# Attention probabilities transposed on VectorE in 32x32 squares and regrouped through DRAM, instead of on TensorE

**Profile.** The page is one execution under the profiler, slowest core; times in us unless marked ns, Lnnn a source line. Parts: engine busy times, 40 slices in busy tenths (PEclk is TensorE's granted clock), DMA queues, the critical chain, the costliest instruction groups (busy, mean ns, idle before and its releaser), DMA issues.

```text
span 674.4 us, 10282 instructions
## 1 busy us (share of the span) xinstructions
PE 661.1 (98%) x3312; PEld 556.6 (83%) x3312; DVE 398.3 (59%) x861; ACT 406.2 (60%) x1265; POOL 461.2 (68%) x436
## 2 busy tenths in 40 slices
PE   8999999999999999999999999999999999988997
PEld 7788888888888888888888888888888888877775
DVE  6665535555556565655555565656566655678751
ACT  3446535766666676667676766666777666565410
POOL 5578834868686868686858686868797776766410
PEclk9999999999999999999999999999999999999999
DMA  7557554311121212121121202120213111000012
GB/s 268 176 179 241 192 190 158 106 48 63 48 63 47 64 48 72 54 63 59 52 79 33 79 31 79 33 79 32 94 52 105 58 49 48 20 2 1 0 48 78
DMA packets 40181, 53.79 MB, mean 80 GB/s; under 512 B 3392, under 2 KB 20544, under 8 KB 40128
## 3 DMA queue, kind: packets, MB, share of 16 engines
q1 hardware_dynamic: 40128, 53.13, 24.4%
HBM read 38.44 MB, written 14.68 MB: 79 GB/s over the span
## 4 chain that ended last, share of the span: by engine, by line
PE 92%; DVE 3%; POOL 2%; ACT 2%; issue 0%; POOLq 0%; DVEq 0%
PE sc L540 9%; PE pj L452 9%; PE ob L453 9%; PE ob L452 9%; PE ob L454 9%; PE pj L454 9%; PE pj L453 9%; PE pv L452 5%; PE pv L454 5%; PE pv L453 5%; PE tl L552 4%; PE tu L453 1%; PE tu L452 1%; PE tu L454 1%; PE tl L452 1%; PE tl L453 1%
## 5 line engine op out<-in xcount | busy, mean ns | idle before, releaser
L763 ACT ACTIVATE probs<-sc,row_min 128x32 f32<-128x32 f32 (+1 forms) x352 | 114.3, 342 | 67.4 <-DVE row_min L1079 67.4
L905 POOL TENSOR_TENSOR probs<-probs,inv_sum 128x256 f32<-128x256 f32 x64 | 39.3, 615 | 120.6 <-DVE inv_sum L1086 120.5
L452 PE MATMUL pj<-xT_hi,wq_hi 128*128 128x512 f32 x256 | 106.6, 416 | 0.0
L454 PE MATMUL pj<-xT_hi,wq_lo 128*128 128x512 f32 x256 | 100.2, 391 | 0.0
L453 PE MATMUL pj<-xT_lo,wq_hi 128*128 128x512 f32 x256 | 99.9, 390 | 0.0
L899 POOL TENSOR_TENSOR rope_sin<-rope_sin,sin_sb 128x512 f32<-128x512 f32 x64 | 83.3, 1302 | 23.8 <-ACT rope_sin L701 23.8
L701 ACT ACTIVATE oT<-pv 128x512 fp32r<-128x512 f32 x64 | 38.1, 596 | 99.5 <-PE pv L454 99.4
L701 ACT ACTIVATE rope_sin<-pj 64x512 f32<-64x512 f32 x128 | 76.0, 594 | 7.0 <-PE pj L454 4.8
L1055 DVE TENSOR_TENSOR pj<-pj,cos_sb 128x512 f32<-128x512 f32 x64 | 44.8, 700 | 57.4 <-ACT rope_sin L701 57.4
L452 PE MATMUL ob<-wo_hi,oT 128*128 128x512 f32 x192 | 75.2, 392 | 1.0 <-DVE oT L1094 1.0
L454 PE MATMUL ob<-wo_hi,oT 128*128 128x512 f32 x192 | 74.8, 389 | 0.0
(11 more groups left out here) (238 smaller groups left out, 1604.1 us busy)
## 6 DMA issues: line engine op xcount, KB each, us to landing
raw<-in_wq SPq DMA_DIRECT2D x32, 256.0 KB, 2.6
v_sb<-values SPq DMA_DIRECT2D x32, 256.0 KB, 3.6
raw<-in_wo SPq DMA_DIRECT2D x32, 256.0 KB, 2.7
values<-pT SPq DMA_DIRECT2D x10, 512.0 KB, 4.8
keys<-k_stage SPq DMA_DIRECT2D x16, 256.0 KB, 2.5
k_sb<-keys SPq DMA_DIRECT2D x16, 256.0 KB, 3.0
values<-stage SPq DMA_DIRECT2D x6, 512.0 KB, 3.6
resid<-in_x SPq DMA_DIRECT2D x8, 256.0 KB, 5.5
```

The source lines that it names most:

```text
L452: nc.tensor.matmul(dst, lhs[0], rhs[0], start=start, stop=False)
L454: return nc.tensor.matmul(dst, lhs[1], rhs[0], start=False, stop=stop)
L763: last = nc.scalar.activation(to, of, ACT.Exp, bias=low, scale=-1.0, accum_out=row_sum[:, i, m, n:n + 1])
```

**Timings so far.**

| what | us |
|---|---|
| median of three runs | 676.5 (675.44 to 676.64) |
| the profiled execution's own time | 676.15 |
| its span | 674.4 |
| PE busy | 661.1 (98%) |
| POOL busy | 461.2 (68%) |
| ACT busy | 406.2 (60%) |
| DVE busy | 398.3 (59%) |

**Computes.**

```python
# x: 2 x 512 x 512; 32 query heads, 8 key/value heads, head dim 128, window of 128 keys
x = x + attn(layernorm(x))
x = x + ffn(layernorm(x))

def attn(x):
    q, k, v = rope(x @ wq), rope(x @ wk), x @ wv
    allowed = (j <= i) & (j > i - 128)
    p = softmax(where(allowed, q @ k.T * sm_scale, lowest), axis=-1)
    return (p @ v) @ wo

def ffn(x):                      # 8 experts of rank 16, gated
    base = x @ W_base.T + b_base
    w = normalised(relu(softmax(x @ W_gate.T) - threshold(x)))
    return base + 2.0 * sum_e w_e * (x @ A_e.T) @ B_e.T
```

**Modification.** Each strip's probabilities are laid out in four squares of 32 columns. ScalarE normalises all four strips (before, two of them were GpSimd's). One VectorE instruction transposes all 32x32 squares of the block into `squares`; one transfer stores them to DRAM and four transfers load them back with keys on the partitions (`zT`), from which the high and low parts are split. The product with the values runs one slot later and uses two PSUM banks in turn. The orders of work on all engines, the tail, and the last product of the feed-forward part (one fp32 product before, three fp32r passes after) change with it.

```diff
-TAIL = 5
+TAIL = 6
...
-        probs = sb("probs", [P, QB, PER_GROUP, P])
+        work = sb("work", [P, QB, SEQ])
...
+        hT_hi, hT_lo, up_hi, up_lo = zT_hi, zT_lo, own_hi, own_lo
...
+            return tu_bank if at % 2 and at < LAST_TWO else pv_bank
...
+        probs = work[:, 0:2, :].rearrange("p b (c m n) -> p b c m n", c=QB, m=QB)
+        squares = work[:, 2, :]
+        zT = work[:, 3, :]
         def strip(at, m):
-            return probs[:, at % QB, m, :]
-        def two_strips(at, m):
-            return probs[:, at % QB, m:m + 2, :]
+            return probs[:, at % 2, :, m, :]
...
+        squares_dram = nc.dram_tensor("squares_moved", (2, P, QB, P), F32, kind="Internal").ap()
...
+            def store_squares(at):
+                sp.wait_ge(squares_ready, at + 1)
+                sp.dma_start(squares_dram[at % 2].rearrange("p c n -> p (c n)"), squares).then_inc(squares_out, 16)
+            def load_squares(at):
+                sp.wait_ge(squares_out, 16 * (at + 1))
+                wait(sp, zT_lo_ready, at)
+                for c in range(QB):
+                    sp.dma_start(zT[c * STRIP:(c + 1) * STRIP, :].rearrange("n (h q) -> n h q", h=PER_GROUP),
+                                 squares_dram[at % 2][:, c, :].rearrange("(h n) q -> n h q", h=PER_GROUP)).then_inc(zT_in, 16)
...
+                if tick - TICKS > LAG:
+                    load_squares(tick - TICKS - LAG - 1)
+                split = weights_at(tick) if tick < TICKS else weights_at(tick - 1) if tick > TICKS else []
+                for at in split:
...
+                if s >= LAG:
+                    store_squares(s - LAG)
+            for at in range(SLOTS - LAG, SLOTS):
+                load_squares(at - 1)
+                store_squares(at)
+            load_squares(SLOTS - 1)
...
-            def transpose_probs(at):
-                pe.wait_ge(probs_a_ready, at + 1)
-                pe.wait_ge(probs_b_ready, at + 1)
-                wait(pe, zT_lo_ready, at)
-                if at == 0:
-                    pe.wait_ge(item_taken, len(ITEMS) - 3)
-                for m in range(QB):
-                    mm = nc.tensor.transpose(tl_bank[:, tok(m)], strip(at, m), eye_sb[:, :])
-                mm.then_inc(zT_done, 1)
             def probs_v(at):
                 w, i = divmod(at, QB)
                 v = v_sb[:, w % 2, :, max(i - 1, 0), :]
-                wait(pe, oT_lo_ready, at)
+                wait(pe, oT_lo_ready, at if at >= LAST_TWO else at - 1)
                 if at == 0:
                     pe.wait_ge(item_taken, len(ITEMS) - 1)
                 pe.wait_ge(v_in[w % 2], 32 * (w // 2 + 1))
                 pe.wait_ge(zT_lo_ready, at + 1)
-                mm = three(pv_bank[:, :], (v[:, 0, :], v[:, 1, :]), (zT_hi, zT_lo), True, i == 0)
+                mm = three(values_bank(at)[:, :], (v[:, 0, :], v[:, 1, :]), (zT_hi, zT_lo), True, i == 0)
                 if i:
                     vd = vd_sb[:, w % 2, :, i - 1, :]
                     pe.wait_ge(vd_lo_ready, w + 1)
                     pe.wait_ge(own_ready, upper_before(at + 1))
-                    mm = three(pv_bank[:, :], (vd[:, 0, :], vd[:, 1, :]), (own_hi, own_lo), False, True)
+                    mm = three(values_bank(at)[:, :], (vd[:, 0, :], vd[:, 1, :]), (own_hi, own_lo), False, True)
                 mm.then_inc(pv_done, 1)
...
+                    mm = nc.tensor.transpose(pj_bank[0][:, tok(c)], normed_y(b)[:, tok(c)], eye_sb[:, :])
...
-                nc.tensor.matmul(ffn_bank[b][:, :], lora_hT[:, b % QB, :], bl_sb, start=False,
-                                 stop=True).then_inc(ffn_done, 1)
+                three(ffn_bank[b][:, :], (hT_hi[:, tok(b % QB)], hT_lo[:, tok(b % QB)]), (up_hi, up_lo), False, True)                    .then_inc(ffn_done, 1)
...
             for s in range(SLOTS + TAIL):
-                if s == SLOTS:
-                    down_and_gate(0)
-                if LAG < s <= SLOTS + LAG:
-                    transpose_probs(s - LAG - 1)
                 if LAG <= s < SLOTS + LAG:
                     scores(s - LAG)
                 if s + 1 < SLOTS:
                     project_head(s + 1)
                 for n in items_at(TICKS + s):
                     project_item(n)
-                if SLOTS < s < SLOTS + 4:
-                    down_and_gate(s - SLOTS)
                 if s == SLOTS + 4:
+                    base(2)
+                if 5 <= s < SLOTS + 5:
+                    probs_v(s - 5)
+                if s == SLOTS + 1:
                     base(0)
-                if s >= 5:
-                    out_projection(s - 5)
-                if 4 <= s < SLOTS + 4:
-                    probs_v(s - 4)
-                if SLOTS - 2 <= s < SLOTS + 4:
-                    transpose_y(s - SLOTS + 2)
-            transpose_y(6)
-            base(1)
-            base(2)
+                if s == SLOTS + 2:
+                    base(1)
+                if s == SLOTS + 3:
+                    down_and_gate(0)
+                    down_and_gate(1)
+                if s == SLOTS + 4:
+                    down_and_gate(2)
+                if s == SLOTS + 5:
+                    down_and_gate(3)
+                if s >= 6:
+                    out_projection(s - 6)
+                if s >= SLOTS - 1:
+                    transpose_y(s - SLOTS + 1)
+            base(3)
             transpose_lora(0)
+            for b in range(QB, BLOCKS - 1):
+                down_and_gate(b)
             transpose_y(7)
-            for b in range(QB, BLOCKS):
-                down_and_gate(b)
-            for b in range(3):
+            for b in range(QB):
                 lora(b)
-            base(3)
-            lora(3)
+            down_and_gate(7)
             base(4)
             base(5)
             transpose_lora(1)
...
+                src = src.rearrange("p (c n) -> p c n", c=QB)
                 if i == 0 or m == 0:
                     parts = [(dst, src)]
-                elif m == 2:
-                    parts = [(dst.rearrange("p (a n) -> p a n", a=2)[:, ::-1, :], src.rearrange("p (a n) -> p a n", a=2))]
                 else:
-                    parts = [(dst[:, m * STRIP:P], src[:, 0:P - m * STRIP]), (dst[:, 0:m * STRIP], src[:, P - m * STRIP:P])]
+                    parts = [(dst[:, m:QB, :], src[:, 0:QB - m, :]), (dst[:, 0:m, :], src[:, QB - m:QB, :])]
...
             def normalise(at):
                 act.wait_ge(inv_ready, at + 1)
-                for m in range(2):
+                for m in range(QB):
                     e = strip(at, m)
                     last = nc.scalar.activation(e, e, ACT.Copy, scale=inv_sum[:, at % QB, m:m + 1])
-                last.then_inc(probs_a_ready, 1)
+                last.then_inc(probs_ready, 1)
             def zT_split(at):
-                act.wait_ge(zT_done, at + 1)
+                act.wait_ge(zT_in, 16 * QB * (at + 1))
                 wait(act, pv_done, at)
                 if at == 0:
                     act.wait_ge(v_out[1], 16 * (2 * BLOCKS // VS))
-                copy(by_head(zT_hi), from_strips(tl_bank)).then_inc(zT_hi_ready, 1)
+                copy(zT_hi, zT).then_inc(zT_hi_ready, 1)
...
             for s in range(SLOTS + TAIL):
-                if s >= 5:
-                    o_split(s - 5)
-                if LAG < s <= SLOTS + LAG:
-                    zT_split(s - LAG - 1)
-                if s % PER_GROUP == 0 and 0 < s <= SLOTS:
-                    vd_split(s // PER_GROUP - 1)
                 if s:
                     for n in items_at(TICKS + s - 1):
                         take_item(n)
-                for at in weights_at(TICKS + s):
-                    weight_split(at)
-                if SLOTS - 1 <= s:
-                    y_split(s - SLOTS + 1)
-                if s == SLOTS + 4:
-                    gate_exp(0)
+                if SLOTS <= s:
+                    y_split(s - SLOTS)
                 if LAG <= s < SLOTS + LAG:
                     exp_pair(s - LAG, 0)
                     exp_pair(s - LAG, 1)
-                if s + 1 < SLOTS:
+                if s + 1 < SLOTS and last_head(s + 1):
                     swap(s + 1)
                 if LAG <= s < SLOTS + LAG:
                     normalise(s - LAG)
+                if s + 1 < SLOTS and not last_head(s + 1):
+                    swap(s + 1)
+                if LAG < s <= SLOTS + LAG:
+                    zT_split(s - LAG - 1)
+                if 5 <= s < SLOTS + 5:
+                    o_split(s - 5)
+                for at in weights_at(TICKS + s):
+                    weight_split(at)
+                if s % PER_GROUP == 0 and 0 < s <= SLOTS:
+                    vd_split(s // PER_GROUP - 1)
+            up_split()
+            gate_exp(0)
             y_split(6)
+            lora_copy(0)
             y_split(7)
-            lora_copy(0)
             gate_exp(1)
...
-            def normalise(at):
-                pool.wait_ge(inv_ready, at + 1)
-                e = two_strips(at, 2)
```

(209 more changed lines are left out.)

12 lines of the change are left out of this document (4 added, 8 removed).

**After the run.** Run time went down by 1.0%.

The changed kernel takes 669.1 us (median of four runs, 667.46 to 669.42) against 676.5 us before: a ratio of 0.9896, with a 95% interval of 0.9877 to 0.9915. It is faster by 1.0%, 7.4 us, where 24.5 us were forecast, and it lies just above the forecast range of 643 to 669. Taken with a margin of 2%, this is the outcome "the same", to which the prediction gave 0.03.

What follows compares the result with a forecast made beforehand. The prediction took TensorE to bound the kernel where the change acts. Transposes, late DRAM transfers, the end and the last product gave 676.5 - 27.5 + 2 + 2 - 1 = 652 us, 8 times in 10 between 643 and 669.

Steps and rivals of the forecast that it cites:

- the 27.5 us that the transposes were worth: TensorE, whole run: four transposes fewer in each of 64 slots, 0.43 us each, all of it on the path.
- four transposes cost 0.43 us of each: TensorE, every slot (one head-block): without the four transposes the slot goes from 8.16 to 7.73 us.
- ScalarE follows: ScalarE, every slot: 5.3 us plus 0.70 for two normalisations and about 0.35 for exponentials, 6.4 of 7.73 us.
- VectorE only gains a transpose of 0.7 us: VectorE, every slot: one added transpose, estimated at 0.7 us like its other passes over 512 columns.
- The road through DRAM just fits: Store and load of squares: 6.1 us plus perhaps 2 us of issue against one slot more; 2 us allowed per run.
- The end of the run costs 2 us: Tail: the last heads arrive later, base products fill most of that, and 2 us are charged.
- the last product gives 1 us back: Last product in three passes: worth under 2 us, entered in the sum as 1 us less.
- The strongest counter-case: ScalarE's new work and landing waits set the slot at 8.5 us, 0.34 us more: 698 us; slower given 0.11.

**Why the prediction missed.**

The main cause of the small gain is the order of work on VectorE. In every fourth slot TensorE waits for the rotated queries of a unit's last head, whose two last steps VectorE does only after the transpose of the squares, which waits for ScalarE's normalisation. The slot is 8.85 us long instead of 7.90 us. 0.74 us of the difference are the order inside the slot: after the projection of that head, ScalarE's swap and normalisation and VectorE's transpose and rotation follow one another for 4.6 us. 0.21 us come from the slot ahead, in which ScalarE stands behind VectorE's low part. In 14 slots the 0.95 us are 13.3 us of the 27.5 us that the transposes were worth. With nothing changed but the order, so that the rotation stands ahead of the transpose in that slot, the kernel took 656.1 us instead of 669.1 us.

Point by point:

- TensorE bounds the slots, and four transposes cost 0.43 us of each: right. The slots that TensorE still bounds went from 8.36 to 7.90 us and from 7.67 to 7.22 us.
- ScalarE follows, because 6.4 us of work fit into a slot of 7.73 us: this is the step that failed. The sum of its work was about right: ScalarE is busy for 318.6 of the 400 us between 150 and 550 us, 6.3 us of a slot. But the room in an average slot was taken for proof. The work is handed between ScalarE and VectorE in a fixed order, and in every fourth slot that chain reaches TensorE 0.95 us late. With two of the four strips normalised on GpSimd again the kernel took 655.9 us: that slot became 8.05 us, as the normalisation on the chain got 0.59 us shorter and ScalarE lost its delay from the slot ahead. With that and the reordering together it took 651.6 us, so the two are cures of one wait and do not add up.
- VectorE only gains a transpose of 0.7 us: the transpose was right at 711 ns, but the low part of the transposed block was taken to stay as it was. It went from 682 to 1076 ns on average, and to about 1.2 us where it lies on the chain. With it computed for half of the columns the kernel took 664.2 us, and the long slot 8.64 us: no shorter low part could give more than these 0.21 us there.
- The road through DRAM just fits: right. With loads of older squares, which need wait for no store, the kernel took 668.3 us. But it is close to being a limit: ScalarE waited 1.2 us for landings between 140 and 560 us in the changed kernel, and 5.0 us once both cures, the reordering and the two strips on GpSimd, had made the slots shorter.
- The end of the run costs 2 us and the last product gives 1 us back: the two together cost more than that; from the scores of block 60 to the end of the span it is 79.1 us before and 82.3 us after. This stretch holds several changes, and the last product in three passes wasn't measured alone.
- The start was left out of the sum. TensorE is idle for 6.1 us between 100 and 150 us, where it never was before. The profile names the same rotation (3.0 us) and the low part and own part of the transposed block (1.4 us each); with both cures together 3.1 us of idle time stay there. With loads of older squares it is 6.1 us as well, so the road through DRAM does not hold it. What does was not tested by itself. Idle time there can cost more than itself: in the profiled execution with the reordering alone, after two waits of 1.4 us, the granted clock was 0.52 from 132 to 136 us and 0.63 from 136 to 140 us, partly at 1.2 instead of 2.4 GHz, and 15 products took 6.2 us instead of 3.5.

The strongest counter-case, in which ScalarE sets the slot at 8.5 us, did not come true either: three of four slots got shorter, and ScalarE still waited for VectorE's row minima 51 times, 61.3 us in all, between 140 and 560 us. Its load mattered only as a part of the chain.

Why the low part got slower can be read from its 64 durations. Before, with its block in PSUM, it took 680 to 693 ns, whether GpSimd was busy or not. After, it took 681 to 683 ns all 14 times that GpSimd was idle throughout, and 1.19 to 1.24 us in 41 of the 48 times that GpSimd was at work as it began. The Trainium skill states in SBUF — State Buffer, section Who interferes with whom, that a VectorE instruction with two inputs in SBUF contends with a GpSimd instruction that reads SBUF, and that the contention is an exclusive lock. The trace agrees that the later one is held up, but by a little less than the whole overlap, as the rows at the end show.

**What to carry to other kernels.**

When work is taken from the engine that sets the pace, check the longest chain through the others in their program order, from the point where the pacing engine hands over its result to the point where it needs the answer, and from the slot ahead too, and not only whether each engine's busy time fits into the shorter slot. An instruction that feeds the pacing engine soon should not stand in program order behind one that waits for a third engine: moving two instructions was worth 13.0 us of 669.1 here. Where two limits lie close together, curing one shows the next: the long slot went from 8.85 us only to 8.64 when the low part was shortened. Gains of cures on the same chain don't add.

**What the runs showed of the hardware.**

I had not expected VectorE and GpSimd to hold each other up in this way. Timeline of the kernel after (start us, us, engine), one low part (L1128) between two GpSimd instructions, and one with GpSimd idle beside it:

```profile
399.10 1.30 POOL L928 TENSOR_TENSOR rope_sin<-rope_sin,sin_sb 128x512 f32<-128x512 f32 x1 [2.39 <-ACT rope_sin L724]
...
399.71 1.23 DVE L1128 TENSOR_TENSOR pT<-work,pT 128x512 fp32r<-128x512 f32 x1
...
400.36 1.74 POOL L935 TENSOR_TENSOR pT<-pT,own_keys 128x512 fp32r<-128x512 f32 x1
...
422.85 1.28 POOL L935 TENSOR_TENSOR pT<-pT,own_keys 128x512 fp32r<-128x512 f32 x1 [0.53 <-ACT pT L724]
...
424.23 0.68 DVE L1128 TENSOR_TENSOR pT<-work,pT 128x512 fp32r<-128x512 f32 x1
```

The first low part begins 0.69 us before GpSimd's instruction ends at 400.40 us, and takes 1.23 us instead of 0.68. The next GpSimd instruction begins at 400.36 us, 0.58 us before the low part ends, and takes 1.74 us instead of 1.28. They lose 0.55 and 0.46 us, somewhat less than the 0.69 and 0.58 us for which the other was still at work.
